# An attention step re-ordered: one score tile ahead of the mixing products, one behind the projection, and a copy moved on ScalarE

## The chip, the cores and the metric

One Trainium2 chip, one of its cores. The metric is the device time of one execution in microseconds (us), lower is better. The kernel before takes 787.33 us (median of 3 runs, 786.85 to 788.58).

## What is computed

A transformer-like block on `x` of 4 x 512 x 512 in fp32. Cut to what matters here:

```python
h = bi_wkv(x, fside, fside, w1, u1, cond)        # forward and backward scans over time, a quotient, a sigmoid gate
q, k, v = heads(h @ Wq), heads(h @ Wk), heads(h @ Wv)          # 16 heads of 32
attn = softmax(q @ k.T / sqrt(32));   std = (attn @ v) @ Wo
dgsa = (splat affinities of q and k, a rank-8 kernel per head) @ v @ Wo
x = x + (1 - blend) * std + blend * dgsa
x = x + binarized_ffn(bi_wkv(x, fside, fside, w2, u2, cond)) + bias
```

## The kernel before

Each engine has a program of its own, written out by hand; they meet at semaphores. The program runs a prologue and then four batches (`body(b)`). A batch has 32 attention steps, called `now` from 0 to 31: four groups `g` of four heads, each of 8 steps `s` (four tiles of 128 keys by two pairs of heads). Then comes an ending of 8 slots: splat forms of the next batch, the output projection, the gate, the feed-forward and the stores. The scans of both `bi_wkv` calls are cut into items, whose parts are spread over the slots by the tables `WITHIN` and `AT_LAST`, mostly on VectorE with some on ScalarE and POOL.

One attention step on TensorE (`body` in the tensor program) issues, in this order:

- `scores_turned` (line 703): the two score products of this step into one of two "unit" PSUM buffers. ScalarE takes their exponential into `probs` (line 1115).
- `score_tile` (line 686), in steps 2 to 6 of a group: 3 or 4 score tiles of the *next* group, each into one of two "scratch" PSUM banks in turn. VectorE reduces each to row maxima (`row_max`, line 1434) and so frees its bank. In the last step of a group the maxima are turned (`turn_maxima`, line 695), negated on VectorE, and moved by a DMA into the operand of the next group's scores.
- `mix_values` (lines 719 and 722): the products of the *previous* step's `probs` with the values and with ones, 8 instructions.
- a share of a projection of the next batch (`project_qk` line 623, `project_v` line 635), when the step lies in one of the `WINDOWS`; `window_at(b, now)[0]` is then not empty. A projection holds a unit buffer until ScalarE has copied it (`copy_qk`, lines 1036 and 1037, or `copy_v`, line 1054). Batches 0 to 2 have windows: steps 0 to 3 and 8 to 31 in batch 0, 7 to 31 in batches 1 and 2, none in batch 3.
- transposes of the next item's inputs (`turn_inputs`, line 599), in the step ahead of a slot that is the `front` of an item; they use scratch banks too. The steps within a batch that are themselves such fronts are 1, 5, 10, 15, 22 and 27.

Where the first tiles stand is set by `early`: 2 tiles ahead of the mixing products, one behind them, the rest behind the projection; with a front, none ahead.

The bank that each use takes is counted out ahead in `scratch_order()` and `unit_order()`; `take_scratch` and `take_unit` wait for the bank's last use to be freed. TensorE, VectorE and ScalarE work through their queues in order, so a wait holds whatever stands behind it.

In the ending of batches 0 to 2 TensorE runs `project_out` (lines 743, 749, 756) with the first 8 score tiles of the next batch's second group between its products, then `turn_keys` (line 660, into a scratch bank), then `project_v` of the next batch with 8 more tiles between its products, then the turn of the maxima and `splat_values` (lines 672 and 677). On ScalarE, `copy_keys` (line 1078) frees the turned keys' bank; `second_gate(b, i)` takes half `i` of the output projection: an exponential (line 1094), two passes that add the bias (line 1097), then, after a clamp on POOL (`cap_gate`, line 571), a logarithm (1103) and an exponential (1105). VectorE multiplies the gate in (`gated_parts`, line 1468) and splits the result for the feed-forward.

Of the kernel before, what the change touches and what calls it, by code (L numbers as in the profile page):

```python
# [31 lines left out]
B, T, C = 4, 512, 512  # L32
# [40 lines left out]
def slot_of(b, s):  # L73
    return PROLOGUE + BODY * b + s
# [22 lines left out]
def doing(slot, part):  # L97

    return [item for item in ITEMS if item.at[Plan._fields.index(part)] == slot]


def fronts(slot):
    return doing(slot, "front")
# [9 lines left out]
def window_at(b, now):  # L113

    for kind, batch, i, first, steps in WINDOWS[b]:
        if first <= now < first + steps:
            n = 2 * NT
            return (kind, batch, i), range((now - first) * n // steps, (now - first + 1) * n // steps), now == first + steps - 1
    return None, range(0), False


def score_tiles(b, g, step):


    first, last = 2, STEPS - 2
    if (g == 0 and b > 0) or (b == B - 1 and g == G - 1):
        return []
    if not first <= step <= last:
        return []
    share, spare = divmod(SM_N, last + 1 - first)  # L130
    s = step - first
    return list(range(s * share + min(s, spare), (s + 1) * share + min(s + 1, spare)))


def turned_ahead(b, g):

    return (g > 0 or b == 0) and (b < B - 1 or g < G - 1)
# [117 lines left out]
def program(nc, x, fside, cond, w1, u1, wq, wk, wv, wo, pos, dirs, log_s, log_a, dstr, gsa, w2, u2, wf, bf, out):  # L255
    ctx = ExitStack()
    with ctx:
# [325 lines left out]
        def _(pe):  # L583
# [26 lines left out]
            def turn_inputs(k):  # L610
                for item in fronts(k):
                    turn_item(item)
# [43 lines left out]
            def turn_keys(b):  # L656
                dst, full = take_scratch("keys", b)
                pe.wait_ge(aff_done, b * 2 + 2)
                for t in range(NT):
                    mm = nc.tensor.transpose(dst[:, P * t:P * t + P], aff[:, 1, P * t:P * t + P], ident[:])  # L660
                mm.then_inc(full, 1)
# [17 lines left out]
            def score_tile(b, g, i):  # L679

                r, t = divmod(i, NT)
                if t == 0:
                    pe.wait_ge(stacked[r], (b * G + g + 1) * (16 * 3))
                dst, full = take_scratch("scores", b * G + g, i)
                head = stack[0:ROWS, g % 2, :, r]
                nc.tensor.matmul(dst[:], head[:, 0, P * t:P * t + P], head[:, 1, :],  # L686
                                 start=True, stop=True).then_inc(full, 1)

            def turn_maxima(b, g):
                dst, full = take_scratch("maxima", b * G + g)  # L690

                for i in (SM_N - 2, SM_N - 1):
                    tile = scratch_use("scores", b * G + g, i)
                    pe.wait_ge(tile.free, tile.before + 1)
                nc.tensor.transpose(dst[0:SM_N, 0:P], maxima[:, g % 2, :], ident[:]).then_inc(full, 1)

            def scores_turned(b, g, s):

                t, pr = divmod(s, PAIRS)
                u, full = take_unit("scores", b, g * STEPS + s)  # L700
                for j in range(2):
                    head = stack[0:MROW + 1, g % 2, :, 2 * pr + j]
                    mm = nc.tensor.matmul(u[:, j, :], head[:, 1, P * t:P * t + P], head[:, 0, :], start=True, stop=True)  # L703
                mm.then_inc(full, 1)
# [79 lines left out]
            def body(b):  # L784
                ahead = b < B - 1
                for g in range(G):
                    for s in range(STEPS):
                        now = g * STEPS + s
                        if s == 0:
                            pe.wait_ge(max_moved, 16 * (b * G + g + 1))  # L790
                        scores_turned(b, g, s)
                        if s == STEPS - 1 and turned_ahead(b, g):
                            turn_maxima(b, g + 1)

                        tiles = score_tiles(b, g, s)
                        early = 0 if fronts(slot_of(b, now)) else 2
                        for i in tiles[:early]:
                            score_tile(b, g + 1, i)
                        if s >= 1:
                            mix_values(b, g, s - 1)  # L800
                        for i in tiles[early:early + 1]:
                            score_tile(b, g + 1, i)
                        use, products, _ = window_at(b, now)
                        if use and use[0] == "v":
                            project_v(use[1], use[2], products=products)
                        elif use:
                            project_qk(use[1], use[2], products)
                        for i in tiles[early + 1:]:
                            score_tile(b, g + 1, i)
                        if b == 0:  # L810
                            if now in FORMS_AT:
                                splat_forms(0, FORMS_AT.index(now))
                            if now == KEYS_AT:
                                turn_keys(0)
                            if now == KV_AT:
                                splat_values(0)
                        if s < STEPS - 1:
                            turn_inputs(slot_of(b, now + 1))
                    mix_values(b, g, STEPS - 1)
                    for h in splats_at(b, g):  # L820
                        splat_mix(b, h)
                    if g < G - 1:
                        turn_inputs(slot_of(b, (g + 1) * STEPS))
                if ahead:
                    splat_forms(b + 1, 0)
                    splat_forms(b + 1, 1)
                for k in range(4):
                    turn_inputs(slot_of(b, S_ALL + k))
                if ahead:
                    def next_tile(n):  # L830

                        i = n - NT * NT // 2
                        if 0 <= i < SM_N:
                            score_tile(b, G + 1, i)

                    project_out(b, next_tile)
                    turn_keys(b + 1)
                    project_v(b + 1, 1, lambda n: next_tile(NT * NT + n))
                    turn_maxima(b, G + 1)
                    splat_values(b + 1)  # L840
                else:
                    project_out(b)
                for k in range(4, ENDING):
                    turn_inputs(slot_of(b, S_ALL + k))
                feed_forward(b)
                for o in range(NT):
                    turn_out(b, o)
                turn_inputs(slot_of(b + 1, 0))
# [63 lines left out]
        def _(act):  # L912
# [162 lines left out]
            def copy_keys(b):  # L1075
                use = scratch_use("keys", b)
                act.wait_ge(use.full, use.before + 1)
                nc.scalar.copy(ka_of(b), use.mem[:]).then_inc(use.free, 1)
                act.wait_ge(use.free, use.before + 1)
                act.sem_inc(ka_copied, 1)  # L1080
# [9 lines left out]
            def second_gate(b, i):  # L1090

                use = unit_use("attended", b, i)
                act.wait_ge(use.full, use.before + 1)
                nc.scalar.activation(sig2[:, i], use.mem[:], ACT.Exp, scale=-1.0).then_inc(sig2_exp, 1)
                for j in range(2):
                    c = 2 * i + j
                    nc.scalar.activation(x1[:, c, :], use.mem[:, j, :], ACT.Identity,
                                         bias=bias_col[:, c:c + 1]).then_inc(x1_done, 1)
                act.wait_ge(sig2_exp, b * (NT // 2) + i + 1)
                act.wait_ge(x1_done, b * NT + (2 * i + 2))  # L1100
                act.sem_inc(use.free, 1)
                act.wait_ge(sig2_capped, b * (NT // 2) + i + 1)
                nc.scalar.activation(sig2[:, i], sig2[:, i], ACT.Ln, bias=1.0).then_inc(sig2_logged, 1)  # L1103
                act.wait_ge(sig2_logged, b * (NT // 2) + i + 1)
                nc.scalar.activation(sig2[:, i], sig2[:, i], ACT.Exp, scale=-1.0).then_inc(sig2_done, 1)  # L1105

            def body(b):
                ahead = b < B - 1
                for g in range(G):
                    for s in range(STEPS):  # L1110
                        now = g * STEPS + s
# [41 lines left out]
                slot_passed(ends[3])  # L1153
                second_gate(b, 0)
                slot_passed(ends[4])
                if ahead:
                    copy_keys(b + 1)
                second_gate(b, 1)
                if ahead:
                    copy_v(b + 1, 1)  # L1160
# [460 lines left out]
```

## Time and profile before

| | before |
|---|---|
| median of 3 runs | 787.33 us |
| the profiled execution | 787.39 us, span 785.6 us |
| TensorE matmuls busy | 669.5 us (85%) |
| VectorE busy | 589.7 us (75%) |
| ScalarE busy | 425.3 us (54%) |
| POOL busy | 88.5 us (11%) |
| mean granted TensorE clock | 0.970 of full speed |

Times inside the profile count from the start of the span. Busy time of TensorE is modelled: matmuls overlap in the array, so the distance between starts tells more than the length of one row. An fp32 product is two matmul instructions. The idle time ahead of an instruction and what released it stand in brackets at the end of a row of the timeline; in the table of lines, behind the bar.

### The profile page before, as it was taken

To read this page: it belongs to the slowest core of one execution; us is meant where nothing else is said; L and a number is where in the kernel's file an instruction comes from. 1 tells how busy PE (TensorE), PEld (TensorE's weight loads), DVE (VectorE), ACT (ScalarE), POOL (GpSimd) and SP (SyncE) were. 2 spreads that over 40 slices of the span, in tenths; PEclk is the share of its full clock that TensorE was granted. 3 is DMA by queue.
4 is the path that set the end of the run, shared out by engine and by line. 5 is a ranking of instruction groups with operands and counts; after the bars stand their busy time and mean duration, and the time that the engine had idled before them with its cause. 6 is when DMAs were issued, how large, how long until landed. Compare 5 with 4: busy or idle time off the path is not lost. (4 is left out here: it accounts for less than half of the span.)

```text
span 785.6 us, 8644 instructions
## 1 busy us (share of the span) xinstructions
PE 669.5 (85%) x2970; PEld 293.2 (37%) x2970; DVE 589.7 (75%) x846; ACT 425.3 (54%) x611; POOL 88.5 (11%) x75
## 2 busy tenths in 40 slices
PE   2368988889989997899988998789998997899996
PEld 1124432233333354233333355333333354333244
DVE  3898898777777788877967788887867788656623
ACT  3457454545554553846564554765655453544733
POOL 3142220100000111200000011110000010000000
PEclk9988999789999999999999999999999999899999
DMA  9411340214030410232240410230330410133011
GB/s 251 166 45 36 80 121 14 67 28 108 28 81 28 122 40 15 81 93 57 52 108 28 109 52 15 82 93 21 75 89 20 95 53 1 54 81 82 1 41 53
DMA packets 64475, 52.39 MB, mean 67 GB/s; under 512 B 8240, under 2 KB 49456, under 8 KB 64432
## 3 DMA queue, kind: packets, MB, share of 16 engines
q1 hardware_dynamic: 53728, 47.37, 23.4%
q10 hardware_dynamic: 10704, 4.47, 2.3%
q8 instruction: 24, 0.39, 0.2%
q14 instruction: 19, 0.16, 0.1%
HBM read 22.33 MB, written 4.19 MB: 34 GB/s over the span
## 5 line engine op out<-in xcount | busy, mean ns | idle before, releaser
L1434 DVE TENSOR_REDUCE maxima<-scratch 128x1 f32<-128x512 f32 x256 | 170.3, 684 | 68.3 <-PE scratch L686 64.8
L1115 ACT ACTIVATE probs<-unit 128x1024 f32<-128x1024 f32 x128 | 130.0, 1020 | 134.6 <-PE unit L703 121.9
L686 PE MATMUL scratch<-stack 96*128 96x512 f32 x256 | 131.1, 537 | 22.6 <-DVE maxima L1434 17.7
L719 PE MATMUL mix_v<-probs,v_sb 128*32 128x512 f32 x512 | 137.5, 617 | 10.8 <-ACT probs L1115 9.0
L722 PE MATMUL mix_s<-probs,sum_w 128*32 128x512 f32 x512 | 137.6, 617 | 0.0
L562 POOL TENSOR_TENSOR num<-num,kt_sb 128x512 f32<-128x512 f32 x32 | 49.6, 1551 | 569.2 <-DVE num L1296 569.2
L703 PE MATMUL unit<-stack 97*128 97x512 f32 x256 | 100.1, 475 | 5.0 <-ACT v_sb L1054 2.6
L686 PEld LDWEIGHTS scratch<-stack 96*128 96x128 f32 x256 | 48.1, 189 | 125.1 <-DVE maxima L1434 69.0
L703 PEld LDWEIGHTS unit<-stack 97*128 97x128 f32 x256 | 43.3, 191 | 62.6 <-issue 44.0
L635 PE MATMUL unit<-wv_sb,h_all 128*128 128x512 f32 x128 | 65.3, 608 | 0.0
L623 PE MATMUL unit<-h_all,wq_sb 128*128 128x512 f32 x104 | 56.6, 626 | 4.1 <-ACT x L1037 2.6
L623 PE MATMUL unit<-h_all,wk_sb 128*128 128x512 f32 x104 | 55.2, 613 | 0.0
L743 PE MATMUL unit<-att,wo_sb 128*128 128x512 f32 x96 | 46.2, 597 | 2.3 <-DVE squares L1387 2.3
L1313 DVE TENSOR_TENSOR_SCAN den<-decays,den 128x512 f32<-128x512 f32 x32 | 41.8, 1308 | 4.6 <-ACT den L998 4.0
L1308 DVE TENSOR_TENSOR_SCAN num<-decays,num 128x512 f32<-128x512 f32 x32 | 43.1, 1346 | 1.8
L1448 DVE TENSOR_TENSOR att<-mix_v,recip 128x512 f32<-128x512 f32 x16 | 11.1, 691 | 40.9 <-ACT recip L1137 40.9
L719 PEld LDWEIGHTS mix_v<-probs,v_sb 128*32 128x32 f32 x512 | 18.8, 108 | 59.3 <-issue 35.6
L1304 DVE TENSOR_TENSOR_SCAN den<-decays,den 128x512 f32<-128x512 f32 x32 | 38.9, 1217 | 0.8
L1296 DVE TENSOR_TENSOR_SCAN num<-decays,num 128x512 f32<-128x512 f32 x32 | 38.9, 1216 | 0.3
L998 ACT ACTIVATE den<-den,decays 128x511 f32<-128x511 f32 x32 | 23.0, 718 | 24.3 <-DVE den L1304 24.3
L1135 ACT ACTIVATE recip<-mix_s 64x512 f32<-64x512 f32 x32 | 18.9, 591 | 29.5 <-PE mix_s L722 29.1
L770 PE MATMUL unit<-parts,sign_t 128*128 128x512 f32 x64 | 27.0, 422 | 8.8 <-DVE parts L1477 6.5
(191 smaller groups left out, 1011.4 us busy)
## 6 DMA issues: line engine op xcount, KB each, us to landing
stack<-parts SPq DMA_DIRECT2D x192, 128.0 KB, 2.5
f_in<-in_fside_BxSxS SPq DMA_DIRECT2D x32, 256.0 KB, 3.0
x_in<-in_x SPq DMA_DIRECT2D x16, 256.0 KB, 3.4
x_res<-in_x SPq DMA_DIRECT2D x16, 256.0 KB, 2.9
out<-x ACTq DMA_DIRECT2D x16, 256.0 KB, 2.4
wq_sb<-in_L_attn_Wq SPq DMA_DIRECT2D x1, 1024.0 KB, 6.9
wk_sb<-in_L_attn_Wk SPq DMA_DIRECT2D x1, 1024.0 KB, 8.8
ratio<-in_L_ffn_weight SPq DMA_DIRECT2D x1, 1024.0 KB, 9.8
```

The costliest lines, as they stand in the source:

```text
L562: nc.gpsimd.tensor_tensor(num[:, item.n % 2], num[:, item.n % 2], kt_sb[:, item.n % 2], ALU.add).then_inc(num_added, 1)
L623: mm = nc.tensor.matmul(use.mem[:, side, :], (wq_sb, wk_sb)[side][:, c, P * g:P * g + P], h1_of(b)[:, c, :], start=(c == 0), stop=(c == NT ...
L635: mm = nc.tensor.matmul(use.mem[:, t, :], h1_of(b)[:, c, P * (2 * i + t):P * (2 * i + t) + P], wv_sb[:, c, :], start=(c == 0), stop=(c == ...
L686: nc.tensor.matmul(dst[:], head[:, 0, P * t:P * t + P], head[:, 1, :], start=True, stop=True).then_inc(full, 1)
L703: mm = nc.tensor.matmul(u[:, j, :], head[:, 1, P * t:P * t + P], head[:, 0, :], start=True, stop=True)
L719: nc.tensor.matmul(mix_v[64 * pr + D * j:64 * pr + D * j + D, :], v_sb[:, t, D * h:D * h + D], probs[:, slot(g, s), j, :], start=(t == 0), ...
L722: mm = nc.tensor.matmul(mix_s[64 - 64 * pr + D * j:64 - 64 * pr + D * j + D, :], sum_w[:], probs[:, slot(g, s), j, :], start=(t == 0), sto ...
L743: nc.tensor.matmul(u[:, j, :], wo_sb[:, g, P * c:P * c + P], att[:, g, :], start=(g == 0), stop=False)
L1115: nc.scalar.activation(probs[:, slot(g, s)], use.mem[:], ACT.Exp, scale=SCALE).then_inc(use.free, 1)
L1308: nc.vector.tensor_tensor_scan(num[:, j], line(item), num[:, j], 0.0, ALU.mult, ALU.add).then_inc(fwd_done, 1)
L1313: nc.vector.tensor_tensor_scan(den[:, j, back], line(item), den[:, j, back], 0.0, ALU.mult, ALU.add).then_inc(bwd_done, 1)
L1434: nc.vector.tensor_reduce(maxima[:, g % 2, i:i + 1], use.mem[:], AX.X, ALU.max).then_inc(use.free, 1)
```

## The change

Two edits. On TensorE, in a step with a projection and without a front, one score tile stands ahead of the mixing products in place of two; one tile then follows the mixing products as before, and the rest (one or two) come behind the projection's share. Steps with a front, and steps without a projection, stay as they are. On ScalarE, the copy of the turned keys moves from ahead of the gate's second half into it: behind its exponential, its bias passes and the freeing of its unit buffer, ahead of the wait for POOL's clamp.

```diff
                         tiles = score_tiles(b, g, s)
-                        early = 0 if fronts(slot_of(b, now)) else 2
+                        early = 0 if fronts(slot_of(b, now)) else (1 if window_at(b, now)[0] else 2)
                         for i in tiles[:early]:
                             score_tile(b, g + 1, i)
@@ second_gate(b, i), ScalarE
                 act.sem_inc(use.free, 1)
+                if i == 1 and b < B - 1:
+                    copy_keys(b + 1)
                 act.wait_ge(sig2_capped, b * (NT // 2) + i + 1)
@@ body(b), ScalarE
                 slot_passed(ends[4])
-                if ahead:
-                    copy_keys(b + 1)
                 second_gate(b, 1)
```

## Rows read from the trace of the kernel before

**Rows 1.** Lines: shapes, count, busy us, mean ns, idle before, releasers.
```profile
L1434 DVE TENSOR_REDUCE maxima<-scratch 128x1 f32<-128x512 f32 x256 | 170.3, 684 | 68.3 <-PE scratch L686 64.8
...
L686 PE MATMUL scratch<-stack 96*128 96x512 f32 x256 | 131.1, 537 | 22.6 <-DVE maxima L1434 17.7 <-ACT kt_sb L975 2.0 <-ACT sig L972 1.6
```
**Rows 2.** Stretches, steps 8-15, batches 0, 2: length, PE, PEld, DVE, ACT, POOL, clock, DMA.
```profile
144.23:186.14 41.91, 36.21 (x133) 13.64 (x134) 33.93 (x53) 20.70 (x29) 4.34 (x3) 0.84 0.23 57
...
515.81:549.25 33.44, 31.54 (x134) 12.58 (x134) 25.62 (x37) 18.68 (x27) 2.84 (x2) 1.00 0.26 63
```
**Rows 3.** Timeline, step 11 of batch 2: start us, length, engine, instruction, idle before.
```profile
527.13 0.47 PE L686 MATMUL scratch<-stack 96*128 96x512 f32 x1 [0.32 <-DVE maxima L1434]
527.79 1.29 DVE L1434 TENSOR_REDUCE maxima<-scratch 128x1 f32<-128x512 f32 x2
...
528.54 0.50 PE L686 MATMUL scratch<-stack 96*128 96x512 f32 x1 [0.94 <-DVE maxima L1434]
...
528.97 0.62 PE L719 MATMUL mix_v<-probs,v_sb 128*32 128x512 f32 x2
...
529.97 0.50 PE L686 MATMUL scratch<-stack 96*128 96x512 f32 x1
...
530.13 1.26 DVE L1434 TENSOR_REDUCE maxima<-scratch 128x1 f32<-128x512 f32 x2
530.30 1.02 PE L623 MATMUL unit<-h_all,wq_sb 128*128 128x512 f32 x2
...
531.16 1.02 PE L623 MATMUL unit<-h_all,wk_sb 128*128 128x512 f32 x2
```
**Rows 4.** Timeline, batch 0: steps 14, 18 and 21.
```profile
177.81 0.49 PE L686 MATMUL scratch<-stack 96*128 96x512 f32 x1 [0.56 <-DVE maxima L1434]
...
198.14 1.12 PE L623 MATMUL unit<-h_all,wq_sb 128*128 128x512 f32 x2 [0.56 <-ACT x L1037]
...
208.32 0.50 PE L686 MATMUL scratch<-stack 96*128 96x512 f32 x1 [0.46 <-DVE maxima L1434]
```
**Rows 5.** Timeline, step 28 of batch 2.
```profile
598.89 1.95 DVE L1434 TENSOR_REDUCE maxima<-scratch 128x1 f32<-128x512 f32 x3
...
599.61 0.50 PE L686 MATMUL scratch<-stack 96*128 96x512 f32 x1 [0.70 <-DVE maxima L1434]
...
601.70 0.50 PE L686 MATMUL scratch<-stack 96*128 96x512 f32 x1
...
601.81 1.28 DVE L1434 TENSOR_REDUCE maxima<-scratch 128x1 f32<-128x512 f32 x2
...
603.36 1.02 PE L703 MATMUL unit<-stack 97*128 97x512 f32 x2
```
**Rows 6.** Timeline, ending of batch 1: keys, gate, value projection.
```profile
466.17 1.02 PE L756 MATMUL unit<-att,wo_sb 128*128 128x512 f32 x2
...
467.91 0.58 ACT L1078 COPY squares<-scratch 128x512 f32<-128x512 f32 x1 [4.68 <-PE scratch L660]
...
468.61 1.02 ACT L1094 ACTIVATE probs<-unit 128x1024 f32<-128x1024 f32 x1
...
469.26 0.79 PE L686 MATMUL scratch<-stack 96*128 96x512 f32 x1
469.53 1.26 ACT L1097 ACTIVATE x<-unit,cols 128x512 f32<-128x512 f32 x2
...
469.90 1.02 PE L635 MATMUL unit<-wv_sb,h_all 128*128 128x512 f32 x2
...
477.48 0.27 PE L695 MATMUL scratch<-ident,maxima 128*16 128x128 f32 x1 [0.88 <-DVE maxima L1434]
...
482.70 1.22 DVE L1468 TENSOR_TENSOR ratio<-ratio,probs 128x1024 f32<-128x1024 f32 x1
```
**Rows 7.** Busy time by stretch: step 11 of batches 0, 1 and 2.
```profile
160.42:168.37 7.95, 6.99 (x19) 2.50 (x17) 5.15 (x8) 1.63 (x2) 0.00 (x0) 0.57 0.00 0
345.57:352.63 7.06, 5.80 (x18) 2.25 (x17) 5.16 (x8) 1.63 (x2) 0.00 (x0) 0.76 0.00 0
526.19:531.62 5.43, 4.17 (x19) 1.61 (x17) 5.05 (x8) 1.63 (x2) 0.00 (x0) 1.00 0.00 0
```

## The prediction, made before the changed kernel was run

> **What bounds the kernel now.** I read the table of lines first. Its largest idle times inside the four attention passes belong to one pair: VectorE's row maxima sat 68.3 us, 64.8 of them until TensorE's score tile of line 686 arrived, and TensorE's score tiles sat 22.6 us, 17.7 of them until VectorE had reduced an older tile [rows 1]. So two engines hand two banks ("scratch") back and forth, and each waits for the other at times. Then the stretches: the second group of heads (steps 8 to 15) takes 41.91 us in batch 0 and 33.44 us in batch 2, of which VectorE works 33.93 and 25.62, TensorE 36.21 and 31.54 [rows 2]. TensorE is the fuller one, and everything it issues is in one queue, so a tile that waits for its bank holds the mixing products, the projection and the next scores behind it. VectorE has a quarter of the stretch free, though not evenly. The end of the program (the last gate, the last feed-forward) is touched by neither edit; what is won or lost in batches 0 to 2 moves it as a whole.
>
> Last the order of time inside a step. Step 11 of batch 2 [rows 3]: the first tile (527.13), the second (528.54) only when VectorE's double reduction that began at 527.79 has read the older tile, a TensorE idle of 0.94; then the mixing products (528.97), the third tile (529.97), four projection products in pairs from 530.30 and 531.16, then the next scores. The mixing products needed nothing of the second tile.
>
> **The change, part 1: the second tile.** A step that has a projection, tiles and no input turn goes from tile, tile, mix, tile, project to tile, mix, tile, project, tile. Per batch the windows cover steps 8 to 31; tiles stand in steps 2 to 6 of each group; 10, 22 and 27 turn inputs and stay as they are. That leaves 12 steps in each of batches 0 to 2, and steps 2 and 3 of batch 0: 38. No instruction, DMA or bank use is added, the banks' order is the same, and no step of SP, POOL or ScalarE moves. Three mixing-to-tile and tile-to-projection handovers per step remain as many, so the edit itself costs TensorE nothing; what counts are the waits.
>
> I walk the changed order through the rows. *Step 11* [rows 3]: tile 527.13, mix 0.43 later (as 528.54 to 528.97) at 527.56, second tile 1.00 later (528.97 to 529.97) at 528.56; its bank is free by then, as the first of the two reductions from 527.79 lasts some 0.65. Projection 0.33 later (529.97 to 530.30), at 528.89, four products of 0.43 (the pairs are 0.86 apart) to 530.61, third tile there, its bank long free, next scores 0.24 later: 530.85. Before, the products ended at 530.30 + 1.72 = 532.02. **1.17 us** are won. VectorE gets the last tile of the step about 0.3 later than in the double reduction of 530.13, in a step where it then ran dry. In the following steps the scan's ScalarE work and the query and key copy follow the earlier projection, and one more small wait of the same kind goes: I carry 1.6 to the group's end in batches 1 and 2. In batch 0 the row at 177.81 shows another 0.56 of idle before a second tile (step 14), about 0.7 with the restart [rows 4]: 1.9 there.
>
> *Step 28* [rows 5]: three reductions in one run from 598.89; first tile at 599.61 after 0.70 idle, which stays, since its bank is what it waits for. The mixing products stood at 601.70 - 1.00 = 600.70 and can start at 599.61 + 0.43 = 600.04; second tile 601.04, four products to 603.09, third tile, scores at 603.33 where the products before ended at 603.36 + 0.4. **0.45** won, but the third tile is reduced at some 603.5 in place of the run at 601.81. In step 30 the last tile now stands right before the turn of the maxima, which needs its reduction: 0.45 from tile to reduction and 0.68 for it, with 0.5 of TensorE work between, so about 0.6 of wait comes back there. Net for this group 0.4, and the same 0.4 for steps 18 to 21 of batches 1 and 2, where the waits are small. Step 26 gives nothing: the input turn behind it waits for VectorE's reductions either way.
>
> *Batch 0* has two more places. In step 21 the row at 208.32 shows 0.46 of idle before the second tile, which goes. In step 18 the projection itself waits 0.56 for ScalarE's copy (198.14); the third tile that stood in that shadow now comes behind it, some 0.2 lost [rows 4]. Net 0.6 with the same walk. Steps 2 and 3: VectorE is full there, 0.2.
>
> Sum: 0.2 + 1.9 + 0.6 + 0.4 = 3.1 in batch 0, 1.6 + 0.4 + 0.4 = 2.4 in batches 1 and 2 each: **7.9 us**. Bounds: not above the 17.7 of [rows 1], which also hold last-batch waits that stay; below, nothing, or a loss (second rival).
>
> The Trainium skill (Perfetto Trace Analysis, Optimization Strategy) says that the same gap repeating on the engine that should be saturated can mean that there are too few buffers for the next tile. The trace has such a gap, at the same step of all three batches. By that page order alone would win nothing, and the sum would be the key copy's loss only: the second rival. The walk speaks against it here, because at 528.56 the bank is free.
>
> **Part 2: the keys' copy.** In batches 0 to 2 it stood ahead of the gate's second half on ScalarE; it now stands behind that half's exponential and two bias passes, ahead of its logarithm. [Rows 6] have batch 1. Now: the last output product pair starts at 466.17 and is over at 467.19; the copy takes 467.91 to 468.49, and the exponential waits for it until 468.61. After: exponential at about 467.24, bias passes 0.92 behind it (468.61 to 469.53) and 1.26 long, to 469.42, a wait of 0.1, copy 469.52 to 470.10. So the gate's first three instructions come 1.4 earlier and the logarithm some 0.7. Nobody gains: VectorE takes the second half only at 482.70, and the bank which the gate frees is next used by the feed-forward.
>
> But the copy also frees the scratch bank that the turned keys hold, 1.6 us later than now, and that bank belongs to the second tile of the value projection (469.26 in the row, effectively 469.66, as the next product follows at 469.90). It can start at 470.15, the next product at 470.49: **0.6 us** of new wait on TensorE. Behind it in the queue stand six tiles, the other products, the turn of the maxima and the keys-times-values product; the loop of product pair and tile is TensorE's own pace (0.86 + 0.24 = 1.10), so nothing makes it up, and the chain from the last reduction through the turn at 477.48 to the gated parts is one run. 0.6 x 3 = **1.8 us lost**. Bounds 0 (the chain behind has slack that I don't see) and 3 x 1.6 = 4.8 (the copy's whole delay).
>
> **Sum.** The profiled execution took 787.39 us, span 785.6 and 1.8 outside it, within 0.1 of the median. 787.4 - 7.9 + 1.8 = **781.3 us**.
>
> **Rivals.** *First: half is given back.* Third tiles reach VectorE up to 1.7 us later (four products), its scans stand behind them in its queue, and what was won at a tile is lost at the next. For: VectorE's run of three reductions in step 28, and 0.45 already shrinks there. Against: a quarter of its time is free [rows 2]. 787.4 - 4 + 1.8 = 785.2.
>
> *Second, slower: the two banks are the limit.* Each wait removed returns at the next tile of the same bank, and the six group ends at steps 14 and 30 pay about 0.5 for the last tile's reduction. With nothing won: 787.4 + 1.8 = 789.2, with the ends 792.2. It decides once a group wins less than the 0.5 that its end costs. For: in step 28 both older tiles were freed by one run of reductions. Against: in step 11 the second tile waited on a scan-delayed reduction, not on the bank count.
>
> *Third: the clock.* Step 11 takes 7.95, 7.06 and 5.43 us in batches 0, 1 and 2 at granted clocks of 0.57, 0.76 and 1.00 [rows 7]: TensorE spent part of the first two at the lower level (1.2 GHz), after step 10 and its tile waits. If a fuller queue keeps the upper level, the 2.5 and 1.6 us come on top: 777.2. The Trainium skill (TensorE: Matmul & The Clock Gate, on the HAM clock gate) has activity open the gate and idling close it, which would favour this. Against: the same order in batch 2 ran at the upper level throughout, so the fall isn't tied to these waits.
>
> **How the numbers follow.** Forecast 0.58 (779 to 784), first rival 0.20 (783.5 to 787), second 0.09, third 0.13 (775.5 to 779). The range runs from 776.5, inside the third, to 786.5, most of the first; outside are the second, the first's end and the far part of the third, about 2 in 10. A measurement of this kernel tells 0.2% (1.6 us) from no change. Faster takes the forecast, the third rival and two thirds of the first: 0.84; same the rest of the first and a little of the second: 0.09; slower 0.07.
>
> **What would show it.** Right: step 11 of batch 2 about 1.2 shorter with the mixing products ahead of the idle; TensorE's idle before line 686 down from 22.6 by 6 or more; a new wait of 0.5 to 0.6 before the second tile behind the turned keys, released by ScalarE's copy, three times; VectorE idle before line 1434 down as the stretches shrink. Wrong: the same idle found before the third tile or the maxima's turn; group lengths of 33.4 unchanged in batch 2; the copy's wait missing, or made up before the turn at 477.48; half-clock stretches at other places than now.

## The result and the profile after

The changed kernel takes **780.38 us** (median of 4 runs, 779.54 to 780.95) where the kernel before, run beside it, takes 787.96 (median of 4, 786.85 to 789.84). The ratio of the medians is 0.990; the ratio estimated with an interval is 0.987 (95%: 0.9838 to 0.9903), so the medians stand at its upper end. Forecast were 781.3 us and a range of 776.5 to 786.5. The profiled execution took 780.95 us with a span of 779.2, against 787.39 and 785.6 before.

The page of the changed kernel, busy time by engine:

```profile
PE 665.8 (85%) x2970; PEld 292.3 (38%) x2970; DVE 591.3 (76%) x846; ACT 426.2 (55%) x611; POOL 90.3 (12%) x75
```

The two lines that answer to [rows 1] (count, busy us, mean ns, idle before, releaser):

```profile
L1434 DVE TENSOR_REDUCE maxima<-scratch 128x1 f32<-128x512 f32 x256 | 171.6, 685 | 63.3 <-PE scratch L686 59.8
...
L686 PE MATMUL scratch<-stack 96*128 96x512 f32 x256 | 144.0, 576 | 16.7 <-DVE maxima L1434 11.9
```

TensorE's idle time ahead of its score tiles fell from 22.6 to 16.7 us, the part that VectorE releases from 17.7 to 11.9. The busy time of line 686 rose from 131.1 to 144.0 with as many instructions: a tile behind a projection is logged some 0.3 longer, as the step's rows show (0.80 against 0.49).

Step 11 of batch 2, which answers to [rows 3], with the idle time before an instruction and its releaser in brackets:

```profile
520.05 0.47 PE L686 MATMUL scratch<-stack 96*128 96x512 f32 x1 [0.33 <-DVE maxima L1434]
520.45 0.62 PE L719 MATMUL mix_v<-probs,v_sb 128*32 128x512 f32 x2
...
521.46 0.49 PE L686 MATMUL scratch<-stack 96*128 96x512 f32 x1
521.79 1.02 PE L623 MATMUL unit<-h_all,wq_sb 128*128 128x512 f32 x2
...
523.10 0.80 PE L686 MATMUL scratch<-stack 96*128 96x512 f32 x1
...
523.75 0.63 PE L703 MATMUL unit<-stack 97*128 97x512 f32 x2
```

The 0.94 us before the second tile is gone: the mixing products stand where it was, and at 521.46 the bank is free. From first tile to next scores it is 3.70 us; the walk of the prediction gave 527.13 to 530.85, which is 3.72.

A word on measuring. The last tile here is logged as 0.80 long and 0.65 ahead of the scores, though its work takes 0.33 to 0.5: what stands directly behind a projection is logged about 0.4 too early (the last two products, 0.43 each from 522.65, end at 523.51, and the tile is logged at 523.10). Before, the scores stood behind the projection, now a tile does, so distances between starts of score products compare unlike things wherever a stretch ends inside the changed steps. ScalarE's exponentials of the scores (line 1117) wait for finished products. The stretches below run from the exponential of one step to that of another; "ending" is from that of step 31 to that of step 0 of the next batch.

The kernel before, in stretches: the endings of batches 0 and 1, then steps 8 to 15, 16 to 23 and 24 to 30 of batch 2 (columns as in [rows 2]):

```profile
254.15:317.08 62.93, 55.89 (x283) 29.99 (x282) 52.28 (x75) 32.74 (x50) 8.17 (x6) 1.00 0.25 66
...
434.49:497.69 63.20, 55.90 (x281) 29.97 (x280) 51.94 (x74) 32.74 (x49) 8.18 (x6) 1.00 0.26 67
...
516.67:550.17 33.50, 31.60 (x134) 12.58 (x133) 25.62 (x37) 18.74 (x27) 2.84 (x2) 1.00 0.29 68
550.17:583.77 33.60, 30.88 (x130) 12.19 (x129) 25.72 (x35) 19.48 (x27) 2.54 (x2) 1.00 0.26 61
583.77:611.79 28.02, 25.06 (x104) 10.12 (x102) 23.30 (x34) 14.32 (x19) 1.26 (x1) 1.00 0.22 54
```

The changed kernel, the same stretches, and the ending of batch 2 as the last line:

```profile
249.25:313.33 64.08, 56.37 (x283) 29.98 (x283) 52.50 (x76) 32.74 (x49) 8.82 (x6) 1.00 0.25 65
...
426.34:490.62 64.28, 56.34 (x281) 29.98 (x281) 52.14 (x75) 32.74 (x50) 8.80 (x6) 1.00 0.25 66
...
509.60:541.57 31.97, 31.09 (x134) 12.51 (x133) 25.96 (x37) 18.73 (x28) 2.85 (x2) 1.00 0.30 72
541.57:574.71 33.14, 30.80 (x130) 12.11 (x129) 25.80 (x35) 19.48 (x27) 2.55 (x2) 1.00 0.26 62
574.71:602.25 27.54, 24.97 (x104) 10.12 (x102) 23.25 (x34) 14.31 (x19) 1.27 (x1) 1.00 0.23 55
602.25:664.72 62.47, 54.86 (x266) 28.53 (x266) 50.38 (x73) 30.09 (x43) 5.98 (x4) 1.00 0.22 58
```

In batch 2 the three groups are 1.53, 0.46 and 0.48 us shorter, at full clock in both kernels. The endings of batches 0 and 1 are 1.15 and 1.08 longer, which is more than the keys' copy was given; the experiments divide that.

The ending of batch 1, which answers to [rows 6]:

```profile
458.55 1.02 PE L756 MATMUL unit<-att,wo_sb 128*128 128x512 f32 x2
...
459.61 1.02 ACT L1094 ACTIVATE probs<-unit 128x1024 f32<-128x1024 f32 x1 [4.01 <-PE unit L756]
...
461.18 1.02 PE L635 MATMUL unit<-wv_sb,h_all 128*128 128x512 f32 x2
...
461.89 0.58 ACT L1078 COPY squares<-scratch 128x512 f32<-128x512 f32 x1
462.53 0.50 PE L686 MATMUL scratch<-stack 96*128 96x512 f32 x1 [0.32 <-ACT squares L1078]
...
462.86 1.02 PE L635 MATMUL unit<-wv_sb,h_all 128*128 128x512 f32 x2
```

The copy stands 2.28 behind the exponential's start (459.61 to 461.89), as forecast (467.24 to 469.52), and the second tile of the value projection now waits for it. The products on both sides of that tile are 1.68 apart; before, they were 1.09 apart (the one ahead of 469.90 stands at 468.81).

And the end of the third group, steps 28 to 31 of batch 2, beside [rows 5]:

```profile
590.55 0.50 PE L686 MATMUL scratch<-stack 96*128 96x512 f32 x1 [0.70 <-DVE maxima L1434]
...
594.27 0.63 PE L703 MATMUL unit<-stack 97*128 97x512 f32 x2
...
600.95 0.80 PE L686 MATMUL scratch<-stack 96*128 96x512 f32 x1
...
602.62 0.27 PE L695 MATMUL scratch<-ident,maxima 128*16 128x128 f32 x1 [0.41 <-DVE maxima L1434]
```

The 0.70 before the first tile stayed, as forecast. From that tile to the next scores it is 3.72 (before 3.75 as logged, 4.15 with the 0.4 that the early start of 603.36 hides). The turn of the maxima now waits 0.41 for the last tile's reduction; before, it waited 0.17.

### The profile page after: what moved, and what is told of

It is laid out like the page before. It is cut to its first block and busy times, and to the rows that moved or that the text cites. A ratio compares the mean times of both kernels' runs of the same rounds, so it can differ in the third digit from the quotient of the medians.

```text
span 779.2 us, 8644 instructions
## 1 busy us (share of the span) xinstructions
PE 665.8 (85%) x2970; PEld 292.3 (38%) x2970; DVE 591.3 (76%) x846; ACT 426.2 (55%) x611; POOL 90.3 (12%) x75
## 5 line engine op out<-in xcount | busy, mean ns | idle before, releaser
L686 PE MATMUL scratch<-stack 96*128 96x512 f32 x256 | 144.0, 576 | 16.7 <-DVE maxima L1434 11.9
L719 PE MATMUL mix_v<-probs,v_sb 128*32 128x512 f32 x512 | 139.1, 624 | 9.9 <-ACT probs L1117 8.9
L703 PE MATMUL unit<-stack 97*128 97x512 f32 x256 | 93.7, 450 | 6.1 <-ACT v_sb L1054 2.6
```

What stands on the lines that cost most here:

```text
L719: nc.tensor.matmul(mix_v[64 * pr + D * j:64 * pr + D * j + D, :], v_sb[:, t, D * h:D * h + D], probs[:, slot(g, s), j, :], start=(t == 0), ...
```

## Experiments

My theory: the order wins what TensorE idled before the second tile, in each step by itself, and the copy's delay costs 0.6 per ending through the bank of the turned keys. Against it stood: the two banks are the limit; late third tiles give half back; the fuller queue keeps the clock up; the copy's delay is hidden. Differences below are between medians on the same chip; the kernel before was run there too (791 to 792 us in the three later comparisons).

**The tile order alone, and the copy alone.** The first kernel has this line and the copy in its old place; the second has only the copy's move.

```diff
-                        early = 0 if fronts(slot_of(b, now)) else 2
+                        early = 0 if fronts(slot_of(b, now)) else (1 if window_at(b, now)[0] else 2)
```

> The tile order of the change alone; the keys' copy stays ahead of the gate's second half. Theory (the copy holds the scratch bank that the value projection's second tile wants, 0.6 us in each of three endings): 1.8 us faster than the change as a whole, so some 9.4 us below the kernel before where the change as a whole was 7.6 below; in its trace no ScalarE-released wait ahead of that tile, products 1.09 us apart there. Rival (the copy's place costs nothing, the chain behind has slack): the same 7.6 us below as the change as a whole.

> The copy's move alone; tiles in the old order. Theory: 1.8 us slower than the kernel before (3 x 0.6), products 1.68 us apart behind the turned keys. Rival one (the gate's earlier start pays for it): within 0.5 us of before. Rival two (its cost was hidden by the tile order and shows only without it): more than 3 us slower.

Measured: order alone 781.62 against 791.96, ratio 0.9867 (0.9843 to 0.9892); copy alone 792.76, ratio 1.0018 (0.9997 to 1.004). So the gain is the order's. It was expected 1.8 us below the change; it stands 10.3 below the kernel before, the change 8.3 and 7.7 below it on another chip, which fits but compares two chips. The copy's cost is too small for its time to be told from nothing, but the stretches tell it. Copy alone, endings of batches 1 and 2:

```profile
433.68:497.47 63.79, 56.19 (x281) 29.90 (x280) 51.92 (x74) 32.74 (x50) 8.83 (x6) 1.00 0.25 66
...
613.20:675.44 62.24, 55.01 (x266) 28.52 (x266) 50.15 (x72) 30.08 (x43) 5.98 (x4) 1.00 0.22 58
```

Batch 1: 63.79 - 63.20 = 0.59. Batch 2 is compared below with a kernel whose ending is the old one at full clock (61.64): 0.60.

**The copy, placed elsewhere in the gate.** One kernel is the change with the copy right behind the exponential of the gate's second half; the other has it behind that half's very last exponential, so that it waits for POOL's clamp too.

```diff
                 nc.scalar.activation(sig2[:, i], use.mem[:], ACT.Exp, scale=-1.0).then_inc(sig2_exp, 1)
+                if i == 1 and b < B - 1:
+                    copy_keys(b + 1)
...
-                if i == 1 and b < B - 1:
-                    copy_keys(b + 1)
                 act.wait_ge(sig2_capped, b * (NT // 2) + i + 1)
```

```diff
-                if i == 1 and b < B - 1:
-                    copy_keys(b + 1)
                 act.wait_ge(sig2_capped, b * (NT // 2) + i + 1)
...
                 nc.scalar.activation(sig2[:, i], sig2[:, i], ACT.Exp, scale=-1.0).then_inc(sig2_done, 1)
+                if i == 1 and b < B - 1:
+                    copy_keys(b + 1)
```

> The change, but the keys' copy stands right behind the exponential of the gate's second half, ahead of the two bias passes. The exponential ends some 1.0 us after the output products, the copy 0.6 later, which is some 0.8 us before the value projection's second tile wants the bank. Theory (it is the time at which the bank comes free that costs, not the copy's being inside the gate): no wait at that tile, the time of the tile order alone, about 9.4 us below before. Rival (the copy inside the gate delays the gate or the freeing of the unit bank, and that costs): 7.6 us below or less.

> The change, but the keys' copy still later: behind the last exponential of the gate's second half, so that the scratch bank comes free 2.2 to 2.3 us later than in the change. Theory (the endings lengthen one for one with the bank): products behind the turned keys 3.9 us apart in place of 1.68, the endings of batches 0 and 1 2.2 us longer than the change's 62.6. Rival (the chain behind has slack beyond the first stall): endings less than 1 us longer.

Behind the exponential: 781.4 against 791.96, ratio 0.9856 (0.9828 to 0.9884). Its timeline in batch 1:

```profile
462.25 1.02 ACT L1094 ACTIVATE probs<-unit 128x1024 f32<-128x1024 f32 x1 [4.01 <-PE unit L756]
463.17 0.58 ACT L1078 COPY squares<-scratch 128x512 f32<-128x512 f32 x1
...
464.27 0.79 PE L686 MATMUL scratch<-stack 96*128 96x512 f32 x1
...
464.90 1.02 PE L635 MATMUL unit<-wv_sb,h_all 128*128 128x512 f32 x2
```

The tile waits for nothing, and the products are back at 1.08 (463.82 to 464.90): a copy 1.4 us earlier behind the exponential takes the whole wait away. Copy last, one execution of 795.56 us:

```profile
469.00 1.06 ACT L1103 ACTIVATE probs<-probs 128x1024 f32<-128x1024 f32 x1 [0.75 <-POOL probs L571]
...
471.05 0.57 ACT L1078 COPY squares<-scratch 128x512 f32<-128x512 f32 x1
...
471.67 0.80 PE L686 MATMUL scratch<-stack 96*128 96x512 f32 x1 [3.00 <-ACT squares L1078]
```

TensorE now idles 3.00 us where the change idled 0.32, and the endings of batches 0 and 2, both at full clock, are

```profile
253.05:319.79 66.74, 56.38 (x283) 30.00 (x283) 52.47 (x76) 32.62 (x50) 8.80 (x6) 1.00 0.24 62
...
614.83:679.96 65.13, 54.84 (x266) 28.52 (x266) 50.39 (x73) 29.97 (x44) 5.99 (x4) 1.00 0.21 56
```

66.74 - 64.08 = 2.66 and 65.13 - 62.47 = 2.66: the extra idle of 2.68 reaches the end of the ending one for one (2.2 was expected, as the bank was thought to come free 2.2 later). In these two endings nothing behind that bank has slack, which speaks against the prediction's lower bound of 0, as do the 0.59 and 0.60.

**One batch, one step.** The new order in batch 2 alone, and in step 11 alone (batches 0 to 2), both with the copy in its old place: `(1 if b == 2 and window_at(b, now)[0] else 2)` and `(1 if window_at(b, now)[0] and now == 11 else 2)`.

> The new tile order in batch 2 alone (12 of the 38 steps), the copy in its old place. In batch 2 neither trace has a stretch at the lower TensorE clock in steps 8 to 31, so this is the order without the clock. Theory (waits go, whatever the clock does): 2.1 us below before, as steps 8 to 31 of batch 2 shrank by 2.1 us in the trace of the change. Rival (most of the 7.6 us came from the clock in batches 0 and 1): under 0.8 us. Rival (waits return at the next tile): 0.

> The new tile order in step 11 of batches 0 to 2 alone, the copy in its old place. Theory (the largest wait, and the query and key copy that follows the earlier projection, carry the second group's gain): steps 8 to 15 of batch 2 take 32.0 to 32.3 us (33.44 before, 31.92 with all steps changed), steps 16 to 23 stay at 33.66, steps 24 to 30 at 27.83; some 4 us below before. Rival (the wait returns at the next tile, and only the order of all steps together wins): 33.2 or more.

Measured: batch 2 alone 785.85 against 791.96, ratio 0.9919 (0.9892 to 0.9946); step 11 alone 785.14 against 791.41, ratio 0.9923 (0.9894 to 0.9951). By stretches, the ending of batch 2 in the first; then in the second steps 8 to 15 of batch 2 and its ending:

```profile
609.47:671.32 61.85, 54.52 (x266) 28.67 (x266) 50.37 (x73) 30.08 (x43) 5.34 (x4) 1.00 0.23 58
```

```profile
513.45:545.82 32.37, 31.30 (x134) 12.66 (x133) 25.72 (x37) 18.85 (x27) 2.85 (x2) 1.00 0.29 71
...
607.42:669.06 61.64, 54.55 (x266) 28.61 (x266) 50.17 (x72) 30.11 (x43) 5.35 (x4) 1.00 0.23 59
```

Step 11 alone takes the group from 33.50 to 32.37: 1.13 of its 1.53. In batch 2 alone, that batch's groups are those of the full change (31.98, 33.13, 27.55), and batches 0 and 1 are those of before. So batch 2 wins its part by itself. Step 11 wins 1.41 between its exponential and the next (7.50 to 6.09) whether alone or with the others; but alone, steps 12 and 13, left in the old order, take 0.10 and 0.21 longer than before. Part of a removed wait does return at the next tiles when these keep the old order. The two endings divide the end of the change's batch: 61.64 with the old order, 61.85 with the new (0.21, the turn's longer wait), 62.47 with the copy behind its bias passes as well (0.62). The times of both kernels fell by more than these rows give: 2.3 for one batch (1.53 + 0.46 + 0.48 - 0.21) against 6.1 timed. Their mean granted clock was higher than that of the kernel before beside them (0.969 against 0.966); that fits, but no run shows it to be the whole.

**Late third tiles.** One kernel puts the third tile ahead of the projection everywhere (tile, mix, tile, tile, project), the other leaves the old order in the last step with tiles of each group (30 among them) so that the turn's wait can't grow, with the copy behind the exponential.

```diff
+                        late = early + (2 if early == 1 else 1)
-                        for i in tiles[early:early + 1]:
+                        for i in tiles[early:late]:
...
-                        for i in tiles[early + 1:]:
+                        for i in tiles[late:]:
```

```diff
+                        early = 0 if fronts(slot_of(b, now)) else (1 if window_at(b, now)[0] and s < STEPS - 2 else 2)
```

> As the tile order of the change, but with both later tiles between the mixing products and the projection, none behind it (tile, mix, tile, tile, project); the copy in its old place. Theory (a tile far behind its bank's last one finds it free, and the projection is what covers the third tile's wait): the third tile waits for the first one's reduction ahead of the projection, and most of the win goes: steps 8 to 15 of batch 2 take 32.4 to 33.2 us against 31.92, and the time is 3 us or more above the tile order of the change. Rival (tiles behind the projection reach VectorE too late, and half of the gain was given back by that): at or below 31.9 us, and faster than the tile order of the change.

> A version meant to beat both: the copy right behind the exponential of the gate's second half, and the new tile order except in the last step with tiles of a group (steps 14 and 30), so that the maxima's turn doesn't wait for a tile issued behind the projection. Theory (that wait takes back most of what step 28 wins): steps 24 to 30 of batch 2 take 27.4 to 27.6 us (27.74 with the change), and with the endings at 61.85 the whole is 2 to 3 us below the change as it is. Rival (step 14 needs the new order more than its end pays): steps 8 to 15 of batch 2 take 32.2 us or more (31.92), and nothing is won.

Third tile ahead: 780.12 against 791.41, ratio 0.9867 (0.983 to 0.9905), so not the 3 us above the order alone that were expected (0.9867 too). Steps 8 to 15 and 24 to 30 of batch 2:

```profile
511.13:543.69 32.56, 31.53 (x134) 12.42 (x133) 25.63 (x37) 18.73 (x27) 2.83 (x2) 1.00 0.29 70
...
576.92:604.45 27.53, 24.97 (x104) 10.11 (x102) 23.23 (x34) 14.32 (x19) 1.27 (x1) 1.00 0.23 55
```

Group one loses 0.59 again (32.56 against 31.97), so there the late third tile is worth something; group three is equal (27.53 against 27.54), and the endings are 0.13 shorter (61.72 against 61.85). By these rows it is some 0.5 us longer in batches 1 and 2 than the order alone. In batch 0 it is the other way in the second of these groups: steps 16 to 23 take 34.70 at full clock against 35.23 with the order alone, as steps 18 and 19 take 5.95 in place of 6.48. The times don't tell the two orders apart.

Old order in the last steps: 781.27 against 791.41, ratio 0.9888 (0.9849 to 0.9927). That is 1.9 us below the change on the same chip where 2 to 3 were expected, but the intervals overlap. Its last group of batch 2 took 29.05 us at a clock of 0.94, so the expected 27.4 to 27.6 can't be read; step 14 of batch 0 took 5.56 against 4.52 with the new order, which is what the old order costs there. The endings of batches 0 and 1:

```profile
251.91:314.85 62.94, 55.93 (x283) 29.97 (x282) 52.25 (x75) 32.76 (x49) 8.82 (x6) 1.00 0.25 66
...
429.18:492.36 63.18, 55.92 (x281) 29.97 (x280) 51.92 (x74) 32.76 (x49) 8.81 (x6) 1.00 0.25 67
```

Those are the endings of before (62.93 and 63.20) although the copy has moved: behind the exponential it costs nothing. It also divides the change's 1.08 in batch 1: 0.59 the copy (63.79 with the copy alone), 0.49 the end of the last group. That 0.49 is no clean loss: in the same batch step 30 is 0.38 shorter (4.12 against 4.50 between exponentials), so what the tile order wins in step 30 is given back at the turn, with 0.1 on top (0.14 in batch 2: 0.07 won, 0.21 lost).

**The change again, and a better version.** The changed kernel was run twice more beside others, unaltered. The last version has the copy behind the exponential and, in the last group only, the third tile ahead of the projection: `late = early + (2 if early == 1 and g == G - 1 else 1)`.

> The changed kernel once more, beside the others on one chip, as the measure for them; and one more profile of the new order. Theory (with the new order TensorE no longer falls to the lower clock in steps 8 to 31 of batches 1 and 2): those six stretches at full clock, 31.9, 33.2 and 29.1 us in batch 1 and 31.9, 33.2 and 27.7 us in batch 2. Rival (where the clock falls is chance): one or two of the stretches 1.6 us longer.

> A version meant to beat the change: its tile order in the second and third group of a batch, both later tiles ahead of the projection in the last group (where that order took 28.69 and 27.34 us for steps 24 to 30 against 29.12 and 27.74), and the keys' copy right behind the exponential of the gate's second half. Theory: stretches of batch 2 at 31.92, 33.18 and 27.34 us and undisturbed endings 0.65 shorter than the change's, so 3 x (0.4 + 0.65) = 3.1 us below the change. Rival (the stretches are not independent, and what the last group wins shows up as a wait at the turn of the maxima or in the ending): less than 1 us.

> The changed kernel beside the combined version on one chip, as its measure. Both theories: stretches as in the two profiles of it so far, but for stretches at the lower TensorE clock, which fell in other places each time; 7 to 10 us below before.

Measured: the change 783.12 against 791.41, ratio 0.9924 (0.9892 to 0.9956), and 783.54 against 791.19, ratio 0.9915 (0.9887 to 0.9942). The better version 779.96 (778.67 to 780.53), ratio 0.9858 (0.9832 to 0.9884), 3.6 us below the change on the same chip, with intervals that just fail to meet. Ending of batch 0 in the better version:

```profile
250.43:313.67 63.24, 56.09 (x283) 30.06 (x283) 52.27 (x76) 32.75 (x49) 8.80 (x6) 1.00 0.25 66
```

64.08 - 63.24 = 0.84 per ending: 0.6 of it the copy, the rest the third tile. Three times that is 2.5. Another 0.36 lies in steps 16 to 23 of batch 0 (35.20 against 35.56 with the change beside it), and 0.7 of the 3.6 stays without a row. The 0.4 per group that was expected of the third tile itself was read from starts of score products, the trap told above: between exponentials the last group is no shorter (27.53 against 27.54 with the change). So the 3.6 came close to the expected 3.1 with one of its two terms missing.

Steps 24 to 30 of batch 1, in the two repetitions of the change:

```profile
402.21:431.99 29.78, 27.16 (x108) 11.15 (x106) 23.49 (x35) 14.81 (x20) 1.27 (x1) 0.94 0.25 61
```

```profile
400.92:430.71 29.79, 27.08 (x108) 11.23 (x106) 23.49 (x35) 14.82 (x20) 1.27 (x1) 0.94 0.25 61
```

In the first profile of the very same kernel this stretch took 28.92 at clock 1.00. So the idea that the new order keeps the clock up in the groups falls: the same program has its slower stretches at other places.

## Why the prediction came out right, and where its terms were off

**Time and sign.** 781.3 against 780.38, and in three comparisons the medians are 7.6, 8.3 and 7.7 us apart where the sum said 6.1. Rows at full clock, taken below group by group, give the order 2.87 us in batch 0 and 2.26 in batches 1 and 2 each, 7.4 in place of 7.9, and the copy minus 1.8; the change as a whole has 0.3 less, by step 17 of batch 0. That leaves 5.3, so 2 to 3 us of the timed gain have no row, and that the time came out within 1 us of the forecast is in part luck.

**Step 11.** Right. 3.70 us from tile to scores, walked as 3.72; 1.19 won of a forecast 1.17. That the mixing products needed nothing of the second tile was all that was used.

**Groups of batches 1 and 2.** 1.6 and 0.4 were forecast for the first two: 1.53 and 0.46 in batch 2. In batch 1 the first group of before fell to a lower clock; against the copy-alone kernel (33.47, full clock, old order) it is 1.48, then 0.47. **The third group was sized too high**: step 28 gave 0.42 to 0.43 as walked (0.45), but the turn's wait took back a little more than step 30 won, net 0.48 - 0.21 = 0.27 in batch 2 and 0.80 - 0.49 = 0.31 in batch 1, not 0.4.

**Batch 0.** The changed kernel and the kernel before ran parts of steps 8 to 15 at different clocks (0.91 and 0.84 for the stretch), but the copy-alone kernel has the old order and ran step 11 of batch 0 at full clock too. Batches 0 and 1, step 11 from exponential to exponential, old order:

```profile
161.92:167.70 5.78, 4.61 (x18) 2.15 (x19) 4.35 (x7) 1.63 (x2) 0.00 (x0) 1.00 0.00 0
345.50:353.00 7.50, 6.33 (x29) 2.62 (x30) 5.83 (x9) 3.57 (x5) 0.00 (x0) 1.00 0.00 0
```

The change takes 4.61 in batch 0, 1.17 less. Step 12 gives 0.23 and step 14 gives 0.83 (5.35 to 4.52; forecast about 0.7), in sum 2.2 where 1.9 was forecast. Step 21 gives 0.74 and step 18 with step 19 loses 0.31, net 0.42 between the exponentials of steps 18 and 24, where 0.6 was forecast: the third tile behind the late projection cost more than the 0.2 put down, and the kernel with that tile ahead of the projection gets it back. Steps 2 and 3 win 0.5 together and step 4 loses it again (5.34 to 5.91), so the 0.2 put down for them is nothing. The last group is 0.77 less 0.55 of its longer ending (1.15 less 0.6 for the copy) = 0.22, not 0.4. One loss was foreseen by nobody: in all three profiles of the change step 17, which has no tile, takes 7.70 where the kernel before and the kernels with either edit alone take 7.37. No run shows why.

**The keys' copy.** Right in mechanism, place and size: 0.59, 0.60 and 0.62 per ending where 0.6 was forecast, zero with the copy 1.4 earlier, 2.66 more with the copy 2.68 later. The wait is logged as 0.32, less than the 0.5 to 0.6 named as its sign; the distance of the products, 1.68 against 1.09, shows the 0.59. The prediction hadn't seen that the same three instructions of the gate could start early without this price, by one line's difference.

**Idle before line 686.** Forecast to fall by 6 or more; it fell by 5.9, with the copies' three new waits (0.32, 0.32 and 0.33) already in it.

**First rival (half is given back).** True of places: steps 2 to 4 and 18 to 19 of batch 0, the turn behind step 30, and 0.31 of 1.41 when step 11 alone is changed. A late third tile gives nothing back by itself in batches 1 and 2: moved ahead, it costs 0.59 in group one and changes nothing in group three. Not true of the sum. **Second (two banks are the limit).** Refuted for the steps that were changed: their waits went with the same two banks. So the repeated gap at step 11, which the Trainium skill (Perfetto Trace Analysis, Optimization Strategy) reads as a possible lack of buffers, was here a matter of order. Of the six group ends only the three behind step 30 paid (0.21 to 0.55); behind step 14, step 15 takes 5.88 with either order in batches 1 and 2. In all, 11.9 us of waits for VectorE remain ahead of the tiles, and no run tried a third bank. **Third (the clock).** Its gain showed in step 11, and by chance. Step 11 of batches 0 and 1, beside [rows 7]:

```profile
161.09:165.74 4.65, 4.33 (x19) 1.78 (x17) 4.47 (x7) 1.63 (x2) 0.00 (x0) 1.00 0.04 11
341.82:346.47 4.65, 4.33 (x19) 1.78 (x18) 4.47 (x7) 1.63 (x2) 0.00 (x0) 1.00 0.02 4
```

Both ran at full clock and took what batch 2 takes, so 2.5 and 1.6 us came on top of the order's part, just as the rival had it. But the order wasn't needed for that: the copy-alone kernel, in the old order, ran both at full clock as well (the two lines above, under batch 0). And in the first repetition batch 0's step 11 took 6.19 at clock 0.72, and batch 1 lost 0.86 in its third group. In the pair of profiles that were compared first, most of that clock gain was given back in the last batch, which took 110.8 us before at a mean clock of 0.98 and 114.5 after at 0.96 (from its first exponential to the end of the span), though neither edit touches it. So "half-clock stretches at other places than now", which the prediction named as a sign of being wrong, came up in each profile and tells nothing. The Trainium skill (TensorE: Matmul & The Clock Gate, What's actually happening) has the number of slow matmuls at the start of one kernel differ from run to run. The three profiles of the changed kernel differ from run to run too, in mid-kernel.

**Open.** How much of the timed 7.6 to 8.3 us is clock, and why the kernels with the order in one batch or one step alone came out 6 us below the kernel before, when their stretches explain a third (2.3 us) and a half (three times 1.13). The one profile of the kernel before is of an execution of 787.39 us, while on the two later chips its runs lie between 786.9 and 794.1; no slower one was profiled.

## What to carry to other kernels

When two engines hand two buffers back and forth, look for work in the waiting engine's queue that needs neither buffer and put it between the two uses: here that alone was worth about 1% with no new buffer (7.4 us of rows). A copy that frees a bank belongs ahead of all work in its queue that nobody is waiting for, and its place should be judged by who uses the bank next, not by whose input it makes. And compare stretches between events that wait for finished work: here starts of matmuls behind a projection were logged early by as much as the effect itself.

## What the runs showed of the hardware

- Three profiles of one program had TensorE at its lower level (1.2 GHz) in different places: batch 1's third group took 28.92, 29.78 and 29.79 us, at clocks of 1.00, 0.94 and 0.94, and the ending of batch 0 64.08, 64.50 and 64.49, at 1.00, 0.97 and 0.97. Spans were 779.2, 785.5 and 780.5 us. A difference of one or two us between two single profiles is no effect of the code until the clock of the stretch is read.
- With the copy last, TensorE idled 3.00 to 3.01 us at the same place of three batches. In batch 1 the clock fell behind it (70.42 us for the ending at 0.93), in batches 0 and 2 it stayed at 1.00. The same idle time was followed by a fall in one batch of three.
- A tile that stands behind the four projection products of step 11 is logged 0.4 us ahead of its work (0.80 long in place of 0.50).
